# The first three groups of the expert-0 stage placed between the last steps of the token loop

## What was changed

Token-loop steps 31 and 32 leave the loop's own pipeline on the five engines' streams (GpSimd keeps its own order) and are taken between expert-0 steps: expert-0 step -1, expert-0 step 0, loop step 31, expert-0 step 1, loop step 32, expert-0 step 2. Expert-0 steps from 3 on follow as before. The expert-0 stage uses other banks of the matmul memory (4 to 7 for the first layer, 2 and 3 for the second), the logits of the last two loop steps go to bank 0, and the routing's sums to banks 0 and 1. The waits for the end of the loop are split: what step 0 needs is waited for there, the rest before step 3. Each routing piece is attached to a step three later than before.

```diff
-        C_LOOP0, C_LOOP1 = 18, 28
+        C_LOOP0, C_LOOP1 = 22, 28
+        C_BANK, C_OUT, COUNT_BANK, HOT_BANK = (4, 6), (2, 3), 0, 1
...
-        def common_pipeline(eng, step):
-            pipeline(eng, step, -1, C_LOOP0, C_LOOP1, GROUPS + 1)
+        FIRST_LAST = GROUPS + 1
+
+        def drain_and_common(eng, step, common, ended=None):
+
+            common(Group(-1, 1))
+            common(Group(0, 0))
+            step(Group(FIRST_LAST // 2, FIRST_LAST % 2))
+            common(Group(0, 1))
+            step(Group((FIRST_LAST + 1) // 2, (FIRST_LAST + 1) % 2))
+            common(Group(1, 0))
+            if ended:
+                ended(eng)
+            pipeline(eng, common, 3, C_LOOP0, C_LOOP1, GROUPS + 1)
...
# SyncE
-            for n in range(SPLIT_END, GROUPS + 3):
+            for n in range(SPLIT_END, FIRST_LAST):
                 step(Group(n // 2, n % 2))
-
-            loop_ended(sp)
...
+                if first and group.n == -1:
+                    for r in range(2):
+                        sp.wait_ge(st_rows[r], 16 * 2)
+                        sp.wait_ge(st_cols[r], 16 * 2)
+                    sp.wait_ge(cv_lo, EXPERTS)
+                    sp.wait_ge(c_ready, 1)
+                if first and group.n == 0:
+                    sp.wait_ge(y2_done, GT * GROUPS)
                 if valid(nxt):
                     load_cols(nxt)
...
# ScalarE
-            pipeline(act, step, loop0=SPLIT_END)
+            pipeline(act, step, loop0=SPLIT_END, last=FIRST_LAST)
...
-            common_pipeline(act, common_step)
+            drain_and_common(act, step, common_step)
...
# VectorE
-            loop_ended(dve)
+            dve.wait_ge(cv_hi, EXPERTS)
             for b in range(2):
-                dve.memset(c_E[b][DK1:E_ROWS, :], X_SCALE)
-                last = dve.memset(fE[b][DK1:E_ROWS, :], X_SCALE)
+                last = dve.memset(c_E[b][DK1:E_ROWS, :], X_SCALE)
             last.then_inc(c_ready, 1)
...
-                if group.n == 0:
+                if group.n == 3:
+                    loop_ended(dve)
+                    for b in range(2):
+                        last = dve.memset(fE[b][DK1:E_ROWS, :], X_SCALE)
+                    last.then_inc(e_ready, 1)
                     which_expert()
-                if group.n == 1:
+                if group.n == 4:
                     count_rows()
...
-                if 5 <= group.n < 5 + TILES // HOT:
-                    mark_places(group.n - 5)
+                if 8 <= group.n < 8 + TILES // HOT:
+                    mark_places(group.n - 8)
...
# TensorE
                 if valid(p3):
+                    if isinstance(group.n, int) and group.n > FIRST_LAST:
+                        at_least(pe, lg_read, p3.n)
...
+                    if isinstance(group.n, int) and group.n == 0 and i == 0:
+                        pe.wait_ge(t2_ev, GT * GROUPS)
+                        pe.wait_ge(y1_done, GT * GROUPS)
                     at_least(pe, c_gelu, GT * group.n + i - 1)
...
-                if isinstance(group.n, int) and 6 <= group.n < 6 + TILES // HOT:
-                    add_tiles(group.n - 6)
+                if isinstance(group.n, int) and 9 <= group.n < 9 + TILES // HOT:
+                    add_tiles(group.n - 9)
...
-            common_pipeline(pe, common_step)
+            drain_and_common(pe, step, common_step)
             pe.wait_ge(rt_done, 1)
+            pe.wait_ge(e_ready, 1)
```

More of the change, by code:

```diff
@@ L400, in build_kernel @@
         c_ready = sem("c_ready")
+        e_ready = sem("e_ready")
         ld_cols = sems("ld_cols", 2)
@@ L499, in low_of, with lg_bank @@
             return n // 2 - 1 if isinstance(n, int) and 2 <= n < SPLIT_END and n % 2 == 1 else None
-        def common_pipeline(eng, step):
-            pipeline(eng, step, -1, C_LOOP0, C_LOOP1, GROUPS + 1)
+        FIRST_LAST = GROUPS + 1
[9 more added lines that the diff above has]
+            pipeline(eng, common, 3, C_LOOP0, C_LOOP1, GROUPS + 1)
+        def lg_bank(group):
+            return 0 if isinstance(group.n, int) and group.n >= FIRST_LAST else LG_BANK
         def tiles_of(group):
@@ L683, in common_step @@
                 nxt, prv = group.shift(1), group.shift(-1)
+                first = isinstance(group.n, int)
+                if first and group.n == -1:
[6 more added lines that the diff above has]
+                    sp.wait_ge(y2_done, GT * GROUPS)
                 if valid(nxt):
@@ L689, in common_step @@
                     load_c_rows(nxt)
-            common_pipeline(sp, common_step)
+            drain_and_common(sp, step, common_step, loop_ended)
             for k in range(2):
@@ L1000, in common_step @@
                         b = c_pair(group, i)
+                        if isinstance(group.n, int) and group.n == 0 and i == 0:
+                            act.wait_ge(y2_done, GT * GROUPS)
+                            act.wait_ge(G_mm, GROUPS)
                         at_least(act, c1_mm, GT * group.n + i + 1)
                         at_least(act, c_lo_done, GT * group.n + i - 1)
-                        act.activation(c_g32[b][:, :, 0:w], ps[:, 2 * b:2 * b + 2, 0:w], ACT.Gelu, scale=inv_h[:, 0:1]).then_inc(c_gelu, 1)
+                        act.activation(c_g32[b][:, :, 0:w], ps[:, C_BANK[b]:C_BANK[b] + 2, 0:w], ACT.Gelu, scale=inv_h[:, 0:1]).then_inc(c_gelu, 1)
                         at_least(act, c_gelu, GT * group.n + i + 1)
@@ L1252, in step @@
                 dt_on, sm_on, ln_on = valid(group), valid(p3), valid(after)
-                lg = ps[:, LG_BANK, LG_COL:LG_COL + GT * EXPERTS].rearrange("p (k e) -> p k e", k=GT)
+                lg = ps[:, lg_bank(group), LG_COL:LG_COL + GT * EXPERTS].rearrange("p (k e) -> p k e", k=GT)
                 cs = Chain(dve, sm_c, p3.n, SM_LINKS)
@@ L1367, in step @@
                     largest_weights()
-            pipeline(dve, step, loop0=SPLIT_END)
-            loop_ended(dve)
+            pipeline(dve, step, loop0=SPLIT_END, last=FIRST_LAST)
+            dve.wait_ge(cv_hi, EXPERTS)
             for b in range(2):
-                dve.memset(c_E[b][DK1:E_ROWS, :], X_SCALE)
-                last = dve.memset(fE[b][DK1:E_ROWS, :], X_SCALE)
+                last = dve.memset(c_E[b][DK1:E_ROWS, :], X_SCALE)
             last.then_inc(c_ready, 1)
@@ L1398, in first_slots @@
                 dve.wait_ge(rt_count, 1)
-                rc.step(dve.tensor_copy(before, ps[:, 6, 0:EXPERTS]))
-                rc.link(dve.tensor_scalar(total_e, ps[:, 6, 16:16 + EXPERTS], float(SLOT - 1), None, ALU.add))
+                rc.step(dve.tensor_copy(before, ps[:, COUNT_BANK, 0:EXPERTS]))
+                rc.link(dve.tensor_scalar(total_e, ps[:, COUNT_BANK, 16:16 + EXPERTS], float(SLOT - 1), None, ALU.add))
                 rc.link(dve.tensor_copy(cnt_i, total_e))
@@ L1441, in name_rows @@
                 dve.wait_ge(hot_mm, TILES // HOT)
-                rc.link(dve.tensor_copy(sums, ps[:, 7, 0:2 * SL]))
+                rc.link(dve.tensor_copy(sums, ps[:, HOT_BANK, 0:2 * SL]))
                 rc.link(dve.tensor_scalar(empty, sums[:, SL:2 * SL], 0.5, float(ROWS), ALU.is_lt, ALU.mult))
@@ L1462, in route_step @@
                     return
-                if group.n == 0:
+                if group.n == 3:
[3 more added lines that the diff above has]
+                    last.then_inc(e_ready, 1)
                     which_expert()
-                if group.n == 1:
+                if group.n == 4:
                     count_rows()
-                if group.n == 3:
+                if group.n == 6:
                     first_slots()
-                if group.n == 4:
+                if group.n == 7:
                     place_rows()
-                if group.n == 5:
+                if group.n == 8:
                     split_places()
-                if 5 <= group.n < 5 + TILES // HOT:
-                    mark_places(group.n - 5)
-                if group.n == 14:
+                if 8 <= group.n < 8 + TILES // HOT:
+                    mark_places(group.n - 8)
+                if group.n == 17:
                     name_experts()
-                if group.n == 16:
+                if group.n == 19:
                     name_rows()
-                if group.n == 17:
+                if group.n == 20:
                     name_places()
@@ L1499, in add_common @@
                         at_least(dve, c_w_done, 2 * (prv.n + 1))
-                    dve.scalar_tensor_tensor(c_rows[prv.par][:, k, 0:D], ps[:, 4 + c_pair(prv, k), 0:D], c_w[prv.par][:, k:k + 1],
+                    dve.scalar_tensor_tensor(c_rows[prv.par][:, k, 0:D], ps[:, C_OUT[c_pair(prv, k)], 0:D], c_w[prv.par][:, k:k + 1],
                                              c_rows[prv.par][:, k, 0:D], ALU.mult, ALU.add).then_inc(base_done, 1)
@@ L1518, in common_step @@
                 add_common(2)
-            common_pipeline(dve, common_step)
+            drain_and_common(dve, step, common_step)
             def slot_step(t):
@@ L1682, in logits @@
```

(23 more changed lines are left out.)

## The program it belongs to

```python
N_EXPERTS, D_FF = 9, 768
def ffn(x):                                # x: 11328 tokens x 192, after a layer norm
    prob = softmax(x @ Ws + bs)
    p, routes = prob.max(-1), prob.argmax(-1)
    h = gelu(einsum('td,edf->tef', x, W1) + b1, approximate=False)
    out = einsum('tef,efd->ted', h, W2) + b2
    common = out[:, 0]                     # expert 0, on every token
    sel = out[token, routes]               # the routed expert
    return where(routes == 0, common, p * sel + (1 - p) * common)
```

## The kernel as it stood

| what | value |
|---|---|
| time, median of three runs (lowest to highest) | 1517.05 us (1512.66 to 1524.87) |
| the profiled execution: its own time, its span | 1517.76 us, 1516.0 us |
| TensorE busy | 1337.7 us, 88% of the span |
| VectorE busy | 1008.8 us, 67% |
| ScalarE busy | 879.8 us, 58% |
| GpSimd busy | 732.0 us, 48% |
| mean granted TensorE clock of the profiled execution | 0.949 |

### Profiler output for the unedited kernel

The page is one execution under the profiler, slowest core; times in us unless marked ns, Lnnn a source line. Parts: engine busy times, 40 slices in busy tenths (PEclk is TensorE's granted clock), DMA queues, the critical chain, the costliest instruction groups (busy, mean ns, idle before and its releaser), DMA issues.

```text
span 1516.0 us, 34491 instructions
## 1 busy us (share of the span) xinstructions
PE 1337.7 (88%) x11551; PEld 1122.6 (74%) x11551; DVE 1008.8 (67%) x2322; ACT 879.8 (58%) x1610; POOL 732.0 (48%) x824
## 2 busy tenths in 40 slices
PE   2868788889988888999986989999979999999996
PEld 1868467667766667777774667777768999999995
DVE  2656688889987889899964577754434545555553
ACT  1212477777877777788855444455535655656563
POOL 1000376777666667777761055500014656566563
PEclk9978799999998999999988999999999999999998
DMA  8765313333223232222112222323322232322331
GB/s 202 192 169 149 105 33 99 117 110 97 88 90 104 86 115 78 78 78 78 63 63 91 83 91 77 94 90 99 98 86 73 79 89 86 86 83 88 88 87 26
DMA packets 111971, 143.50 MB, mean 95 GB/s; under 512 B 12656, under 2 KB 91069, under 8 KB 111718
## 3 DMA queue, kind: packets, MB, share of 16 engines
q1 hardware_dynamic: 96936, 109.60, 24.2%
q0 software_dynamic: 11968, 29.86, 7.0%
q10 hardware_dynamic: 2944, 2.42, 0.8%
HBM read 95.11 MB, written 48.45 MB: 95 GB/s over the span
## 4 chain that ended last, share of the span: by engine, by line
PE 50%; DVE 24%; DMA 8%; issue 7%; ACT 4%; POOL 3%; SPq 1%; ACTq 1%; DVEq 0%; POOLq 0%
PE ps L1839 11%; PE ps L1790 7%; DMA arena<-in_L_ffn_W_dram 5%; PE ps L1640 4%; PE ps L1859 3%; PE ps L1860 3%; PE ps L1861 3%; DVE arena L1233 3%; PE ps L1605 2%; PE ps L1803 2%; PE ps L1805 2%; PE ps L1804 2%; DVE arena L1158 2%; DVE arena L1243 2%; DVE arena L1249 2%
## 5 line engine op out<-in xcount | busy, mean ns | idle before, releaser
L1531 DVE SCALAR_TENSOR_TENSOR arena<-arena,g_scale 128x512 f16<-128x512 f32 x159 | 119.3, 750 | 135.6 <-ACT arena L1019 135.6
L814 POOL DMA_INDIRECT arena<-ffn_rows,arena x106 | 109.3, 1031 | 187.3 <-DMA ffn_rows<-arena 155.2
L1016 ACT ACTIVATE arena<-ps,inv_h 128x512 f32<-128x512 f32 x159 | 107.3, 675 | 157.1 <-PE ps L1839 157.1
L1839 PE MATMUL ps<-arena,w_all 128*128 128x256 f16 x1590 | 186.5, 275 | 1.9 <-DVE arena L1541 1.9
L1491 DVE SCALAR_TENSOR_TENSOR arena<-arena,g_scale 128x768 f16<-128x768 f32 (+1 forms) x90 | 92.8, 1039 | 129.1 <-ACT arena L1006 129.1
L1839 PEld LDWEIGHTS ps<-arena,w_all 128*128 x1590 | 155.1, 98 | 22.7 <-issue 2.3
L822 POOL DMA_INDIRECT out_dram<-arena x106 | 107.4, 1013 | 126.8 <-DVE arena L1547 108.6
L1790 PE MATMUL ps<-arena,w_all 128*128 128x384 f16 (+1 forms) x900 | 158.0, 328 | 10.7 <-DMA arena<-n_cols 10.6
L1003 ACT ACTIVATE arena<-ps,inv_h 128x768 f32<-128x768 f32 (+1 forms) x90 | 79.9, 888 | 148.9 <-PE ps L1790 148.9
L531 POOL TENSOR_TENSOR arena<-arena 128x768 f32<-128x768 f32 x60 | 130.9, 2201 | 56.5 <-DVE arena L1258 56.5
L1859 PE MATMUL ps<-w_all,arena 128*128 x636 | 156.5, 246 | 1.0 <-DVE arena L1547 1.0
(11 more groups left out here) (270 smaller groups left out, 3439.5 us busy)
## 6 DMA issues: line engine op xcount, KB each, us to landing
ffn_rows<-arena SPq DMA_DIRECT2D x30, 576.0 KB, 3.6
arena<-in_txt_dram SPq DMA_DIRECT2D x128, 96.0 KB
arena<-in_L_ffn_W_dram SPq DMA_DIRECT2D x18, 576.0 KB, 5.9
w_all<-in_x_dram SPq DMA_DIRECT2D x16, 588.0 KB
n_cols<-arena SPq DMA_DIRECT2D x30, 288.0 KB, 2.9
arena<-n_cols SPq DMA_DIRECT2D x30, 288.0 KB, 3.1
ffn_rows<-arena SPq DMA_DIRECT2D x29, 289.5 KB, 2.6
arena<-ffn_rows SPq DMA_DIRECT2D x29, 288.0 KB, 2.9
```

What stands on the lines that cost most here:

```text
L1531: dve.scalar_tensor_tensor(g_lo[t.par][:, cs, :], g32[i].rearrange("p (c t) -> p c t", c=2), g_scale[:, 0:1], g_hi[t.par][:, cs, :], ALU.m ...
L1839: last = nc.tensor.matmul(o, W[0:n, bass.ds(e, 1), c * P:(c + 1) * P], r, start=m == 0, stop=m == 4)
```

## Forecast, written ahead of the run

The prediction took the relay of the last loop steps, not TensorE, as the limit there. Step 3 starting 6 us earlier, plus perhaps 1 us from a warmer start, gave 1510 us, 8 times in 10 between 1501 and 1519.

## Timing with the edit

New time over old: 1.0047, so close to no change.

The kernel after takes 1523.03 us (median of 19 runs, 1515.46 to 1532.11) where the kernel before takes 1516.1 us (19 runs, 1505.52 to 1525.28). The ratio is 1.0047, with a 95% interval of 1.0025 to 1.0068: about 7 us slower. The forecast was 1510 us, 7 us under the 1517.05 us of the kernel before that were known then.

A forecast was written before the change was run, and what follows sets the result against it.

The forecast's parts named there:

- the relay of the loop's last steps: Last two loop steps: layer norm, transpose, copy and logits set the pace; TensorE busy only 2.12 us from 800 to 810 us.
- ScalarE's normalising behind the Gelus: ScalarE: normalising, at 793.67 us before, now follows all of group 0's Gelus; the same again in step 32.
- new gaps of about 4, 4 and 6 us: TensorE: new idle time of about 4 us for the first column load, 4 in step 31, 6 in step 32.
- the sum for the start of step 3: First-layer matmuls of expert-0 step 3 put at about 836 us, 6 us earlier than those at 842.22 us.
- 24 us of expert-0 work: Within the roughly 49 us before step 3: 5 us for group 0 and two steps of 9.61 us.
- 5 us of the loop's tail: Within the same roughly 49 us: about 5 us of TensorE work belonging to the loop's tail.
- it would be low for a part: TensorE's clock low through part of the new gaps; no separate cost given.
- The forecast's own way to the slower side: Gaps keep the clock near 0.62 through three groups, costing some 10 us, about 1522 us; no chance of its own given.
- the routing's waits move behind three groups: Routing pieces keep their distance to their steps; stalls move behind three groups, not removed; three fewer steps follow the stall.
- the gain at step 3 reaches the end as it is: From step 3 to the kernel's end: the 6 us gain stays whole, perhaps 1 us more from a warmer start.

## Afterwards

### Why the prediction was wrong

**The main cause.** The change makes the kernel 1.0047 (1.0025 to 1.0068) times as long, about 7 us, because the interleaved work hides no waiting and the matmuls behind the gaps run longer. On TensorE, VectorE and ScalarE a whole expert-0 step is issued ahead of a whole loop step. So ScalarE starts the normalising of group 28 at 809.59 us, right behind the last of group 0's work, where in the kernel before it ran at 793.67 us; GpSimd and then TensorE wait for it: TensorE idles for 3.0 us at group 28 and 4.0 us at group 29. From the output product of group 28 to the first-layer matmuls of group 3 TensorE idles for 18.9 us before and 18.3 us after, and it is busy 2.1 us longer. The kernel before has routing work in that stretch; with the routing alone moved three steps later it takes 61.75 us, so against that the change costs 4.9 us: 3.9 us of busy time and 1.0 us of idle time. Issuing the normalising of the two loop steps ahead of the Gelus, on ScalarE alone, brought the kernel to 0.9982 (0.995 to 1.0014) of the time before; taking both loop steps ahead of all expert-0 work brought it to 0.9986 (0.996 to 1.0012). Both intervals lie below that of the change, so the order in which the work is issued decides whether the change loses time; neither run is shown faster than the kernel before.

**What was right.** The forecast said that the relay of the loop's last steps (layer norm, transposes, copies and logits, passed from engine to engine, each waiting for the one before), and not TensorE, sets the time there; that the new order puts expert-0 work ahead of the relay in every queue, with ScalarE's normalising behind the Gelus; and that TensorE gets new gaps of about 4, 4 and 6 us. Measured are 5.0 us for the first columns, 3.0 + 1.65 = 4.7 us in loop step 31 and 3.98 + 1.65 = 5.6 us in loop step 32.

**The term that was mis-sized.** The step that failed is the sum for the start of step 3: it took the matmuls at full speed. From gaps of 14 us and 24 us of expert-0 work and 5 us of the loop's tail the forecast put step 3's matmuls 43 us behind the end of VectorE's loop step 30, 6 us earlier than before. Measured are 846.09 - 795.06 = 51.0 us. Counted from the output product of group 28 they came after 66.64 us instead of 65.17 us, so 1.5 us later than before. The sum had no price for the clock; it was only said that it would be low for a part. The first-layer matmuls that lead groups 0, 1 and 2 took 7.79, 4.79 and 6.08 us. At the upper level (2.4 GHz, granted clock 1.00) 20 take 3.43 us and 10 more take 1.63 us, so these would take 5.06, 3.43 and 3.43 us: 6.7 of the 8 us that the sum lacks are the clock, and the gaps, at 15.3 us in place of 14, about make up the rest. TensorE had idled for 3 to 5 us shortly before each of these bursts. The kernel before pays for low clock in this stretch as well, but less: by the same figures its 50 first matmuls, one run of 9.81 us, lose about 1.5 us, and the output product of group 29 loses 1.7 us, as it takes 4.81 us there and 3.09 us in the kernel after. Of the kernel before:

```profile
792.18 4.81 PE L1672 MATMUL ps<-Wo,arena 128*128 128x192 f32 x18
```

The forecast's own way to the slower side, a clock near 0.62 through all three groups, 10 us lost and 1522 us in all, came near the time by luck. At 0.62 of the clock 24 us of work would take 39 us, 15 us more and not 10; and the clock was not that low throughout: the three leading bursts ran at 0.64, 0.71 and 0.55, and the matmuls behind the second of them at 1.00. Nor does the clock alone explain the loss: with the normalising alone moved ahead TensorE was busy as long (48.89 against 48.39 us, granted clock 0.78 against 0.80) and the kernel about 10 us faster, and with the two loop steps first it was busy almost as long (47.84 us, 0.78) and the kernel about 9 us faster. Matmuls added in the gaps raised the clock for two of the three groups, delayed the first, and left the kernel at 1.0037 (1.0008 to 1.0067), so what the clock alone costs stays open.

**The routing.** The forecast said that the routing's waits move behind three groups and that the gain at step 3 reaches the end as it is. The first half holds: with only the routing moved, step 3 began 3.4 us earlier and the kernel took 0.9998 (0.9973 to 1.0023) of the time. The second half doesn't follow from it: a part of what step 3 gains is the routing's own waits, which come back later. From the output product of group 28 to the first matmul of the routing's marking the kernel before takes 885.98 - 777.05 = 108.9 us, the kernel with the routing alone moved 912.57 - 775.76 = 136.8 us and the kernel after 920.55 - 779.45 = 141.1 us, the last two with three more steps of 9.61 us, 28.8 us, ahead of it. So with the routing alone moved 1.0 us of the 3.4 us is left by there; the kernel after, 1.5 us behind at step 3, is 3.3 us behind.

**The table loads.** The forecast didn't see that the alternation of Gelus and exponentials adds four table loads to ScalarE. They take 4 x 1.28 = 5.1 us of its time, and next to nothing of the kernel's is shown: with Tanh in place of Gelu in the three groups it took 1.0039 (1.0014 to 1.0063) of the time before, and step 3 began 0.3 us earlier. The Trainium skill, ScalarE: Activation LUTs, section What ACT_TABLE_LOAD costs, gives about 1283 ns for the load and, with a drain of about 1380 ns, 2.66 us for a switch. The load agrees with the trace; the drain does not show here: a load that began at 815.53 us was followed by the exponential at 816.83 us, so a switch took 1.30 us.

**What stays open.** In the profiles the kernel after ends 5.8 us later than the kernel before, 2.4 us of which are there before the changed part begins, where single executions differ by several microseconds. So the split of the 7 us between idle time, clock and the steps behind rests on one execution of each kernel; the direction rests on the timed runs.

### What to carry to other kernels

Interleaving two stages fills the gaps of one with the work of the other only if the instructions that the gap waits for are issued ahead of the filler in every queue on the way; step by step in one common order the waits merely move behind the filler. Before such a change, follow each wait of the relay back through the engines and ask what will stand in front of its first instruction; here it was four instructions on ScalarE. And price a burst of matmuls that follows a gap at the clock that the rows show behind such gaps.

### What the runs showed of the hardware

The granted clock did not follow from filling a gap as such. In the kernel with added matmuls 44 of 128 columns, issued back to back, took 4.85 us, about 110 ns each, at a granted clock of 0.50, and the next 20 matmuls of 384 columns ran at the upper level for nearly all of their time (3.62 us, 0.94). But 20 matmuls that followed bursts of 28 and 14 added matmuls, with 1.71 us of idle time between the bursts, ran mostly at the lower level (6.26 us, 0.54), and in the same kernel 20 others that followed bursts of 36 and 14, with 1.98 us between them, at the upper one (3.42 us, 1.00).
